# Attention outputs to the output projection's layout: transposes, or a store to DRAM and a fetch

### What is the reference?

```python
xn = x * rsqrt(mean(x * x, -1) + EPS) * norm_w
q, k, v = heads(xn @ w_q) * rf, heads(xn @ w_k) * rf, heads(xn @ w_v)
scores = where(causal, q @ k.T / 4, -inf)          # query head 4 * r + j uses key head j
s = softmax(scores) @ v                            # 16 heads x 16 elements = 256 columns
attn = x + s @ w_o
y = layernorm(x + attn)
x_scale = max(abs(y).max() / 127, EPS)             # over all batches
z = (clip(round(y / x_scale), -128, 127) @ w8.T) * x_scale * weight_scale.T + bias
out = layernorm(y + z)
```

### Which lines change?

Finished chunks are copied to one of two `o_sb` buffers, and ScalarE stores them to a DRAM tensor `outputs` through its own DMA queue. The sync engine fetches two units of one chunk at a time into `sT`, with the 16 elements of 8 heads on 128 partitions, and a second DMA fetches the denominators, each repeated for 16 partitions, into `denom_inv`. VectorE inverts 128x512 denominators at a time, GpSimd multiplies (VectorE for the last), and "wo" reads `sT`. The jobs "out" and "sT" are gone. In the last batch all four "wo" jobs come after the last step; before, two of them were put in the steps 43 to 46. Some smaller jobs have other steps, and the sync engine loads a half of `qst` in two calls at different places.

```diff
-OUT_HEAD, JOB_HEAD, SIDE_HEAD = 2, 0, 2
+READ_HEAD, JOB_HEAD, SIDE_HEAD = 2, 0, 2
...
-OUT_STEPS = 2, 6
-ST_STEPS = 3, 5, 9, 11
-WO_STEPS = 4, 7, 10, 12
+WO_STEPS = 4, 6, 11, 12
...
-SUMSQ_STEP = 3
-RMS_STEP = 7
-SCALE_STEPS = [8, 9, 14, 16]
+SUMSQ_STEP = 1
+RMS_STEP = 5
+SCALE_STEPS = [9, 10, 14, 16]
+INVERT_STEPS = [24, 36, 47, 6]
+JOIN_STEPS = [28, 40, 1, 7]
...
-LAST_STEPS = 43, 44, 45, 46
-LAST_JOBS = ("sT", 0), ("wo", 0), ("sT", 1), ("wo", 1)
...
-        o_sb = sb("o_sb", [P, CHUNK])
-        denom_inv = sb("denom_inv", [P, 4, NKV])
-        s_sb = sb("s_sb", [P, TILES, DM])
-        sT = sb("sT", [P, HALVES, 2 * P])
+        o_sb = sb("o_sb", [P, 2, CHUNK])
+        denom_inv = sb("denom_inv", [P, 2, CHUNK])
+        sT = sb("sT", [P, HALVES, SEQ])
...
+        outputs = nc.dram_tensor("outputs", [2, UNITS, P, SEQ], F32).ap()
...
# sync engine
+            def fetch_outputs(k, b):
+
+                h, c = divmod(k, 2)
+                cols = slice(c * CHUNK, (c + 1) * CHUNK)
+                sp.wait_ge(o_stored[c], b * 64 + 32 * h + 32)
+                if b:
+                    sp.wait_ge(full["wo"], b * 4 - 2 + 2 * c)
+                if b or k >= 2:
+                    sp.wait_ge(joined, b * 4 + k - 1)
+                heads = outputs[b % 2, 2 * h:2 * h + 2, :, cols].rearrange("u (j d) n -> (u j) d n", d=VW)
+                sp.dma_start(sT[:, h, cols], heads[:, 0:DH]).then_inc(s_in[k % 2], 16)
+                sp.dma_start(denom_inv[:, k % 2], heads[:, DH:DH + 1].broadcast_to([8, DH, CHUNK])).then_inc(s_in[k % 2], 16)
...
-                load_q(1, b)
+                load_q(2, b)
+                if not first:
+                    fetch_outputs(3, b - 1)
+                load_q(3, b)
...
+                fetch_outputs(0, b)
                 load_max(2, b)
...
+                fetch_outputs(1, b)
                 load_max(3, b)
                 if not last:
                     store_parts(2, b + 1)
+                    load_q(1, b + 1)
+                fetch_outputs(2, b)
+                if not last:
                     load_max(0, b + 1)
...
# TensorE
-                elif kind == "out":
-
-                    pe.wait_ge(o_read, b * 8 + i + 1)
-                    for t in range(4):
-                        last = pe.transpose(bank_[:, t * P:(t + 1) * P], o_sb[:, t * P:(t + 1) * P], ident[:, :])
-                elif kind == "sT":
...
                 elif kind == "wo":
-                    wait_read(pe, "sT", i, b)
+
+                    pe.wait_ge(joined, b * 4 + 3 + i // 2)
...
-            job("out", 7, b, 1, ("wo", 1, b))
             pe.wait_ge(bank_read, NB * UNITS * NMB)
-            for i in (2, 3):
-                job("sT", i, b, 1, None, banks_a[i])
-            for i in (2, 3):
-                job("wo", i, b, 1, None, banks_b[i - 2], True)
+            for i in range(4):
+                job("wo", i, b, 1, None, banks_b[i])
...
# ScalarE
-                act.activation(o_sb[:, :], ps_o[:, :], ACT.Copy).then_inc(o_read, 1)
+                n = b * 4 + i // 2
+                if n:
+                    act.wait_ge(o_stored[c], 16 * n)
+                act.activation(o_sb[:, i % 2], ps_o[:, :], ACT.Copy).then_inc(o_read, 1)
+
+            def store_output(b, i):
+
+                u, c = divmod(i, 2)
+                act.wait_ge(o_read, b * 8 + i + 1)
+                act.dma_start(outputs[b % 2, u, :, c * CHUNK:(c + 1) * CHUNK], o_sb[:, i % 2]).then_inc(o_stored[i % 2], 16)
...
+                        if head == 3:
+                            if s == 5:
+                                store_output(b, 2 * u)
+                            if s == 1 and u:
+                                store_output(b, 2 * u - 1)
+                            if n == 1 and not first:
+                                store_output(b - 1, 7)
...
# VectorE
-                elif kind == "out":
-
-                    u, c = divmod(i, 2)
-                    o = bank_.rearrange("p (t j w) -> p t j w", t=4, w=VW)
-                    dve.reciprocal(denom_inv[:, :, :], o[:, :, :, DH]).then_inc(denom, 1)
...
+            def invert(k, b):
+
+                dve.wait_ge(s_in[k % 2], b * 64 + 32 * (k // 2) + 32)
+                dve.reciprocal(denom_inv[:, k % 2], denom_inv[:, k % 2]).then_inc(inverted, 1)
...
+                    if n in INVERT_STEPS:
+                        k = INVERT_STEPS.index(n)
+                        if k < 3:
+                            invert(k, b)
+                        elif not first:
+                            invert(k, b - 1)
...
-            job("out", 7, b, 1)
+            job("wo", 0, b, 1, banks_b[0])
+            job("wo", 1, b, 1, banks_b[1])
+            invert(3, b)
+            dve.wait_ge(inverted, NB * 4)
+            dve.tensor_tensor(sT[:, 1, CHUNK:SEQ], sT[:, 1, CHUNK:SEQ], denom_inv[:, 1], ALU.mult).then_inc(joined, 1)
...
# GpSimd
+            def join(k, b):
+
+                h, c = divmod(k, 2)
+                cols = slice(c * CHUNK, (c + 1) * CHUNK)
+                pool.wait_ge(inverted, b * 4 + k + 1)
+                pool.tensor_tensor(sT[:, h, cols], sT[:, h, cols], denom_inv[:, k % 2], ALU.mult).then_inc(joined, 1)
```

More of the change, by code:

```diff
@@ L84 @@
 STEP_ROOM = 384
-PE_ROOM = {"xT": 60, "kv": 180, "q": 180, "vT": 60, "out": 60, "sT": 60, "wo": 180}
-DVE_ROOM = {"kv": 160, "q": 160, "out": 160, "wo": 400}
+PE_ROOM = {"xT": 60, "kv": 180, "q": 180, "vT": 60, "wo": 180}
+DVE_ROOM = {"kv": 160, "q": 160, "wo": 400}
 MAX_STEP = 8
-OUT_STEPS = 2, 6
-ST_STEPS = 3, 5, 9, 11
-WO_STEPS = 4, 7, 10, 12
+WO_STEPS = 4, 6, 11, 12
 XT_STEPS = 13, 15, 16, 17
@@ L108 @@
 for _u in range(UNITS):
-    put(_u * UNIT_STEPS + OUT_STEPS[1], "out", 2 * _u)
-    if _u:
-        put(_u * UNIT_STEPS + OUT_STEPS[0], "out", 2 * _u - 1)
     put(_u * UNIT_STEPS + MAX_STEP, "max", (_u + 1) % UNITS, 1 if _u == UNITS - 1 else 0)
-put(OUT_STEPS[0], "out", 2 * UNITS - 1, -1)
-for _i, _s in enumerate(ST_STEPS):
-    put(_s, "sT", _i, -1)
 for _i, _s in enumerate(WO_STEPS):
@@ L143 @@
 assert JOBS[LAST_MAX][0] == "max" and LAST_MAX + 2 < STEPS
-NJOB = {"xT": 4, "kv": 2, "q": 4, "vT": 1, "max": UNITS, "out": 2 * UNITS, "sT": 4, "wo": 4}
+NJOB = {"xT": 4, "kv": 2, "q": 4, "vT": 1, "max": UNITS, "wo": 4}
 def banks_at(n, first=False):
@@ L178, in jobs_of @@
                 found[n] = kind, i, b + of, of & 1
-        if last and n in LAST_STEPS:
-            assert n not in found
-            found[n] = *LAST_JOBS[LAST_STEPS.index(n)], b, 0
     return found
@@ L208, in attention_ffn @@
         rope_sb = sb("rope_sb", [P, SEQ])
-        w8_bf = sb("w8_bf", [P, HALVES, DM], BF16)
         w8T = sb("w8T", [P, HALVES, DM], BF16)
@@ L238, in attention_ffn @@
         prob = sb("prob", [P, 3, NKV, CHUNK])
+        w8_bf = prob[:, 1, 0].bitcast(BF16)[:, 0:HALVES * DM].rearrange("p (h n) -> p h n", h=HALVES)
         w8_sb = prob[:, 0].bitcast(I32).rearrange("p (h n) w -> p h (n w)", h=HALVES)
-        o_sb = sb("o_sb", [P, CHUNK])
-        denom_inv = sb("denom_inv", [P, 4, NKV])
-        s_sb = sb("s_sb", [P, TILES, DM])
-        sT = sb("sT", [P, HALVES, 2 * P])
+        o_sb = sb("o_sb", [P, 2, CHUNK])
+        denom_inv = sb("denom_inv", [P, 2, CHUNK])
+        sT = sb("sT", [P, HALVES, SEQ])
         resid = sb("resid", [P, TILES, DM])
@@ L264, in attention_ffn @@
         z_shift = [sb(f"z_shift{p}", [P, TILES]) for p in range(2)]
-        z = [s_sb, resid] + [prob[:, p].rearrange("p j (t d) -> p (j t) d", d=DM) for p in range(2)]
+        z = [sT.rearrange("p h (a d) -> p (h a) d", d=DM), resid] + [prob[:, p].rearrange("p j (t d) -> p (j t) d", d=DM) for p in range(2)]
         ps_t = ctx.enter_context(nc.psum_tensor("ps_t", [P, RING, CHUNK], F32))
@@ L317, in attention_ffn @@
         o_read = sem("o_read")
-        denom = sem("denom")
+        o_stored = [sem(f"o_stored{p}") for p in range(2)]
+        s_in = [sem(f"s_in{p}") for p in range(2)]
+        inverted = sem("inverted")
+        joined = sem("joined")
         stats_done = sem("stats_done")
@@ L412, in load_k, with load_q @@
                 load_stack(kst[par], 0, slice(0, NKV), K_ORDER, b, k_in)
-            def load_q(half, b):
-                for j, heads in enumerate((slice(0, NKV), slice(NKV, 8))):
-                    load_stack(qst[half], 1 + half, heads, Q_ORDER, b, q_in[2 * half + j])
+            def load_q(u, b):
+                half, j = divmod(u, 2)
+                load_stack(qst[half], 1 + half, slice(NKV * j, NKV * (j + 1)), Q_ORDER, b, q_in[u])
+            def fetch_outputs(k, b):
[9 more added lines that the diff above has]
+                sp.dma_start(denom_inv[:, k % 2], heads[:, DH:DH + 1].broadcast_to([8, DH, CHUNK])).then_inc(s_in[k % 2], 16)
             def load_max(u, b):
@@ L446, in batch @@
                     wait_apart(sp, pv_done, b * STEPS)
-                load_q(1, b)
+                load_q(2, b)
+                if not first:
+                    fetch_outputs(3, b - 1)
+                load_q(3, b)
```

(54 more changed lines are left out.)

### What does the profiler show before the change?

The page is one execution under the profiler, slowest core; times in us unless marked ns, Lnnn a source line. Parts: engine busy times, 40 slices in busy tenths (PEclk is TensorE's granted clock), DMA queues, the critical chain, the costliest instruction groups (busy, mean ns, idle before and its releaser), DMA issues.

```text
span 1246.9 us, 23552 instructions
## 1 busy us (share of the span) xinstructions
PE 1146.2 (92%) x7461; PEld 498.5 (40%) x7461; DVE 1012.1 (81%) x3194; ACT 914.6 (73%) x2134; POOL 421.1 (34%) x631
## 2 busy tenths in 40 slices
PE   5499989999999999999999999999999999988664
PEld 2123433444344434543354434543454335334442
DVE  5588778888888888888888887888888888953898
ACT  4147767788777877687778777787768776876797
POOL 2013432235223521443223522352244321223586
PEclk9569999999999999999999999999999999999665
DMA  3732460305130343006120603033300611000123
GB/s 109 160 52 69 149 128 9 45 2 104 39 53 2 65 78 53 2 14 129 27 28 2 115 28 51 2 68 75 53 2 16 127 30 25 2 2 1 34 102 135
DMA packets 45818, 68.23 MB, mean 55 GB/s; under 512 B 10240, under 2 KB 27392, under 8 KB 45696
## 3 DMA queue, kind: packets, MB, share of 16 engines
q1 hardware_dynamic: 45696, 66.74, 26.1%
HBM read 41.81 MB, written 24.12 MB: 53 GB/s over the span
## 4 chain that ended last, share of the span: by engine, by line
PE 73%; POOL 6%; issue 6%; DVE 5%; DMA 4%; ACT 3%; SPq 2%; POOLq 0%; ACTq 0%; DVEq 0%
PE ps_o L585 21%; PE ps_t L567 19%; PE ps_m L553 18%; PE ps_j L536 4%; PE ps_j L508 3%; POOL qkv L1206 3%; PE ps_j L523 2%; ACT prob L754 2%; PE ps_j L503 2%; DMA scratch<-parts 2%; DMA qst<-max_rows 1%; DVE masked L937 1%; PE ps_j L530 1%; PE ps_j L497 1%; POOL z_rstd L1156 1%
## 5 line engine op out<-in xcount | busy, mean ns | idle before, releaser
L754 ACT ACTIVATE prob<-ps_t 128x512 f32<-128x512 f32 (+3 forms) x1536 | 686.9, 496 | 246.1 <-PE ps_t L567 242.0
L937 DVE CUSTOM_DVE_ANT_0 masked<-ps_m,causal 128x128 bf16<-128x128 f32 (+3 forms) x1024 | 446.9, 486 | 77.2 <-PE ps_m L553 70.3
L567 PE MATMUL ps_t<-qst,kst 99*128 99x512 bf16 (+3 forms) x1536 | 480.0, 330 | 8.4 <-DMA qst<-max_rows 6.5
L553 PE MATMUL ps_m<-kst,qst 96*128 96x512 bf16 (+3 forms) x1536 | 453.4, 336 | 23.8 <-DMA qst<-scratch 18.4
L941 DVE TENSOR_REDUCE maxes<-ps_m 128x1 f32<-128x512 f32 x512 | 331.6, 685 | 54.5 <-PE ps_m L553 49.6
L1171 POOL TENSOR_SCALAR_AFFINE_SELECT prob<-prob 128x512 f32<-128x512 f32 x256 | 163.1, 637 | 583.6 <-ACT prob L754 583.6
L585 PE MATMUL ps_o<-prob,vst 128*32 128x512 f32 (+3 forms) x3072 | 328.6, 500 | 4.0 <-ACT o_sb L763 2.7
L553 PEld LDWEIGHTS ps_m<-kst,qst 96*128 96x128 bf16 x1536 | 140.4, 98 | 285.2 <-DVE maxes L937 92.8
L567 PEld LDWEIGHTS ps_t<-qst,kst 99*128 99x128 bf16 x1536 | 147.8, 98 | 185.4 <-ACT prob L754 109.2
L585 PEld LDWEIGHTS ps_o<-prob,vst 128*32 128x32 f32 x3072 | 61.5, 108 | 130.9 <-issue 84.8
L937 DVE DVE_READ_ACCUMULATOR2_ANT maxes<- 128x1 f32 x1024 | 84.9, 83 | 0.0
(11 more groups left out here) (133 smaller groups left out, 891.4 us busy)
## 6 DMA issues: line engine op xcount, KB each, us to landing
qst<-scratch SPq DMA_DIRECT2D x192, 128.0 KB, 5.6
scratch<-parts SPq DMA_DIRECT2D x15, 768.0 KB, 5.8
rows<-in_L_attn_x_dram SPq DMA_DIRECT2D x8, 1024.0 KB, 8.5
kst<-scratch SPq DMA_DIRECT2D x48, 128.0 KB, 4.3
out_dram<-prob SPq DMA_DIRECT2D x8, 512.0 KB, 2.9
scratch<-parts SPq DMA_DIRECT2D x10, 384.0 KB, 4.0
out_dram<-s_sb SPq DMA_DIRECT2D x4, 512.0 KB, 2.9
out_dram<-resid SPq DMA_DIRECT2D x4, 512.0 KB, 2.9
```

Source lines behind the costliest of these rows:

```text
L553: last = pe.matmul(ps_m[:, g, n * length:(n + 1) * length], qst[u // 2][0:KROWS, NKV * (u % 2) + j, qt * P:(qt + 1) * P], kst[par][0:KROWS ...
L567: pe.matmul(ps_t[:, i % RING, q0:CHUNK], kst[par][:, head, kt * P:(kt + 1) * P], qst[u // 2][:, NKV * (u % 2) + head, c * CHUNK + q0:(c + ...
L754: act.activation(prob[:, n % 3, head, q0:CHUNK], ps_t[:, i % RING, q0:CHUNK], ACT.Exp, scale=DH ** -0.5).then_inc(exped, 1)
L937: last = dve.tensor_tensor_reduce(masked[:, i % 2, m * length:(m + 1) * length], view[:, m, :], causal[:, CHUNK - length:CHUNK], 1.0, NEG, ...
```

### What were the times without the change?

| what | value |
| --- | --- |
| median of 3 runs | 1245.55 us |
| the profiled execution: time, span | 1249.05 us, 1246.9 us |
| TensorE busy | 1146.2 us (92%) |
| VectorE busy | 1012.1 us (81%) |
| ScalarE busy | 914.6 us (73%) |
| GpSimd busy | 421.1 us (34%) |
| chain that ended last: TensorE's share | 73% |
| sync engine's DMA queue | 66.74 MB, 26.1% of 16 engines' span |
| `qst<-scratch`, 128 KB, issue to landing | 5.6 us |
| `out<-prob`, 512 KB, issue to landing | 2.9 us |

### What happened to the run time?

Run time went up by 7.6%.

The changed kernel took 1339.85 us (median of 4 runs, 1338.27 to 1342.75) against 1245.74 us for the kernel before in the same measurement: a ratio of 1.0758, 95% interval 1.0726 to 1.079. It is slower by 94 us. The profiled execution has a span of 1340.8 us (1246.9 us before).

What follows compares the result with a forecast made beforehand. TensorE was taken to pace the attention batches, busy 129.44 us of a 131 us period. The terms summed as 1245.5 - 56 + 25 + 8 + 7 = 1229.5 us; predicted 1229 us, range 1194 to 1264.

Steps and rivals of the forecast that it cites:

- the tighter fit: Attention batches: VectorE's work grows to some 119 us a period against TensorE's 124 us; charged 8 us.
- These 33 us: Attention: 25 us for 31 long reciprocals holding VectorE, at 0.8 us each, plus 8 us for VectorE's fuller load.
- The cover of 2.5 us: TensorE's maximum pass: three banks, one consumed every 0.84 us, were to bridge about 2.5 us of each reciprocal.
- The length of a reciprocal: VectorE in attention: 512 elements estimated at about 3.1 us from two short reciprocals, 99 us in all.
- VectorE's sum: Attention: VectorE's work grows by about 56 us, to some 119 us a period, and still fits.
- The saving on TensorE: Attention: transposes of outputs and scaled outputs leave TensorE, 38.5 us and 18.0 us; 56 us taken off.
- The end: After the last batch: store, fetch and long reciprocal in series replace four transposes, copies and a short multiply; 7 us.
- The way to the other side: Attention: VectorE without cover, each reciprocal costing TensorE about 2 us, 62 us, giving 1258 us; slower given 0.33.

### Why was the prediction wrong?

The forecast was 1229 us, the measurement 1339.85 us. The main cause of the slowdown: the change replaced VectorE's short reciprocals by 32 of 128x512 elements, 3.346 us each in one piece, and each stops TensorE, which paces the attention. With them cut to 16 columns and all else kept, the kernel took 1225.15 us: they cost 114.7 us, more than the whole slowdown, and the rest of the change gains 20 us. Put alone into the kernel before, 31 such reciprocals cost 111 us.

- **The step that failed: "TensorE's maximum pass has a ring of three banks ... about 2.5 us of cover. I charge 0.8 us for each of 31, 25 us, and 8 us for the tighter fit".** These 33 us measured 114.7 us, 3.6 us for each reciprocal. The cover of 2.5 us took the mean pace of the fills, a ring that is empty when the reciprocal starts, and a VectorE that goes back to the banks at once. One of the four reciprocals of a batch, from the changed kernel's timeline:

```profile
506.64 3.34 DVE L952 RECIPROCAL denom_inv<-denom_inv 128x512 f32<-128x512 f32 x1
...
506.85 0.38 PE L556 MATMUL ps_m<-kst,qst 96*128 96x512 bf16 x1
...
507.23 0.39 PE L556 MATMUL ps_m<-kst,qst 96*128 96x128 bf16 x4
...
509.90 1.22 DVE L940 TENSOR_REDUCE maxes<-ps_m 128x1 f32<-128x512 f32 x2
...
510.59 0.61 PE L556 MATMUL ps_m<-kst,qst 96*128 96x512 bf16 x1 [2.86 <-DVE maxes L940]
```

TensorE gets to fill only two banks (the second with four short matmuls), so one of the three was full when the reciprocal began; and it fills them 0.38 us apart, where the mean of 0.84 us counts the other work of a period in. At 507.73 us, 1.1 us after the reciprocal's start, it stands still, and stays so for 2.86 us, though VectorE goes straight back to the banks. The other three reciprocals of this batch stop it for 2.60, 2.15 and 2.65 us. In the one with 2.15 us all three banks could be filled, but VectorE had the projection's addition and statistics to do right behind the reciprocal, 5.5 us from one bank to the next. Even with reciprocals of 192 columns, 1.345 us, about half the assumed cover, TensorE waited 2.6 us a batch for the banks, against 0.2 us with 16 columns.
- **A term was missing: the clock.** Behind these stops TensorE's granted clock fell from 1.00 to 0.50 for some microseconds, though TensorE was busy again. In a batch of 147 us that cost 7.5 us (busy time 135.28 us against 127.75 us for the same instructions), beside 9.5 us of idle time. The Trainium skill says in "TensorE: Matmul & The Clock Gate", Part 1, that the default state is throttled and activity releases it; that fits the rows: 1.00 up to a stop, then 0.50, then 1.00 again. Cutting the reciprocals in four pieces brought the clock of the period read back to 1.00 and the kernel to 1270.85 us.
- **The length of a reciprocal was nearly right**: an estimate of 3.1 us from two short ones, 3.346 us measured. From lengths of 512 and 192 columns the slope is (3346 - 1345) ns / 320 columns = 6.25 ns a column, for the 5.8 ns forecast. The Trainium skill names, in "VectorE: DVE Perf Modes", "First, the fixed hardware budget", an iterative divide with a repeat count of 8 for this instruction. No run here shows how it works inside; what the rows show is that it is nearly five times as long as VectorE's 128x512 multiply into `sT`, 0.69 us.
- **VectorE's sum was right and not enough.** An estimate of 119 us a batch became 122.22 us, well under the period of 146.94 us. (The prediction's own terms give 111.31 + 56/8 = 118 us for VectorE and 129.44 - 56/8 = 122 us for TensorE, not 124 us, in a window 2.6 us shorter than the period of 133.56 us; none of this moves the forecast.) A share of busy time below one tells nothing about one long instruction that the next bank's reading has to wait for. The added work in short pieces has a price too: with four pieces, each under 1 us, the kernel took 1270.85 us, 46 us above the one with 16 columns, and some 13 us of TensorE's waits there are for GpSimd, where a moved multiply came in front of a mask.
- **The saving on TensorE was charged too high: 56 us.** Without the long reciprocals the period fell from 133.56 to 129.95 us; TensorE's busy time fell by 4.25 us and its idle time rose by 0.64 us. From the first maximum reduction to the last, over the attention, that is 32 us (1037.4 to 1005.3 us). The charge was the transposes' busy time, 0.150 us for each one (38.5 us for 256 and 18.0 us for 120); on the kernel before's chain of waits four of them take 0.44 us, 0.11 us each, which is part of the difference. The rest was not traced.
- **The end was charged 7 us and took 11.9 us** (from the last maximum reduction to the end of the span, 138.05 us before and 149.96 us after; 146.66 us with the short reciprocals). In series there now stand the store, the fetch, the reciprocal and the product (VectorE's 128x512 multiply), as the changed kernel's timeline shows:

```profile
1223.47 0.33 ACTq L765 DMA_DIRECT2D outputs<-o_sb  x1
...
1228.42 0.58 SPq L421 DMA_DIRECT2D denom_inv<-outputs  x1
...
1233.52 3.35 DVE L952 RECIPROCAL denom_inv<-denom_inv 128x512 f32<-128x512 f32 x1 [4.44 <-DMA denom_inv<-outputs]
1236.90 0.69 DVE L1036 TENSOR_TENSOR sT<-sT,denom_inv 128x512 f32<-128x512 f32 x1
1237.65 3.06 PEld L539 LDWEIGHTS ps_m<-w_o_sb,sT 128*128 128x128 f32 x8 [10.77 <-DVE sT L1036]
1237.65 3.78 PE L539 MATMUL ps_m<-w_o_sb,sT 128*128 128x256 f32 x8 [10.36 <-DVE sT L1036]
```

From the store's issue to the reciprocal's start 10.05 us pass, and TensorE is idle for the last 10.36 us before the product is done. So 8.6 us of the 11.9 us come with the new path and order, and 3.3 us are the long reciprocal.
- **The way to the other side** was named: no cover, and so about 2 us of TensorE for each reciprocal. The stops of 2.15 to 2.86 us bear that out. Its time, 1258 us, had the idle time without the clock and kept the saving of 56 us.

The terms close over the profiled executions: attention -32.1 us for the rest of the change and +114.0 us for the reciprocals (1119.3 - 1005.3 us), the end +11.9 us, together +93.8 us; the spans differ by 93.9 us.

### What carries over to other kernels?

An engine with free time in its sum can still stop the pacing engine: take the longest single instruction added to its queue, together with what stands right behind it, and compare that with how long the other engine's buffers really last. Here three banks at a mean of 0.84 us lasted 1.1 us and not 2.5 us, because fills come in bursts and a bank was full already. A layout change that spreads a divisor over more elements multiplies the divisions; here 64 reciprocals of 16 columns became 32 of 512. And where the pacing engine is TensorE, a stop can cost more than its length: in a batch, 9.5 us of idle time brought 7.5 us of lower clock with it.

### What was not expected of the hardware?

The granted clock of TensorE fell to 0.50 in the middle of the attention, after single stops of 2 to 3 us in an engine that was otherwise busy, and stayed there for over 3 us of full work. In the period of the kernel before from 504.90 to 638.46 us it was 1.00. But that kernel has such falls too, two in the middle of its attention, each behind a stop of 1.6 us for a DMA. One of them, by timeline and by window:

```profile
748.99 0.39 PE L567 MATMUL ps_t<-qst,kst 99*128 99x512 bf16 x1 [1.56 <-DMA qst<-max_rows]
```

```profile
749.00:750.00 1.00, 1.00 (x7) 0.36 (x11) 0.36 (x1) 0.52 (x2) 0.00 (x0) 0.96 0.00 0
750.00:751.00 1.00, 1.00 (x9) 0.13 (x2) 0.34 (x2) 0.56 (x2) 0.00 (x0) 0.50 0.00 0
```

So the length of a stop does not settle whether a fall follows: this one of 1.56 us brought one, and in the run with a shorter reciprocal in each batch, the four stops of 1.35 to 2.06 us of the batch with 384 columns brought none (clock 1.00). What else decides it stays open. And ScalarE's own DMA queue was cheap: 64 issues of 0.33 us, with no wait of note behind them, in a kernel that without the long reciprocals was faster than before.
